# Masking attention scores on VectorE as it takes the row maxima, instead of by mask products on TensorE

**Trace summary.** One profiled execution on the slowest core, in us unless ns is written; L12 is line 12 of the kernel. 1 busy time (PEld: TensorE's weight loads), 2 busy tenths in 40 slices (PEclk: granted clock), 3 DMA queues, 4 the chain that ended last, 5 costly groups with the idle time before them and its releaser, 6 DMA issues.

```text
span 242.6 us, 7145 instructions
## 1 busy us (share of the span) xinstructions
PE 232.8 (96%) x2579; PEld 178.8 (74%) x2604; DVE 202.7 (84%) x480; ACT 163.7 (67%) x316; POOL 79.9 (33%) x135
## 2 busy tenths in 40 slices
PE   6699999899999999999999999999999999999995
PEld 2665459776778779788787797887888888865474
DVE  3878779996889999999999999998999537268793
ACT  2567785446879888889788788898898500344660
POOL 8144577000023524344335243443354000300320
PEclk9799999999999999999999999999999999999999
DMA  6999992103011025034141160251424150000005
GB/s 212 241 392 311 179 174 54 35 3 87 3 43 47 1 53 120 6 83 87 38 100 35 46 127 0 77 97 33 99 41 89 32 57 0 3 0 0 3 1 173
DMA packets 43128, 19.30 MB, mean 80 GB/s; under 512 B 33820, under 2 KB 42856, under 8 KB 42856
## 3 DMA queue, kind: packets, MB, share of 16 engines
q1 hardware_dynamic: 41912, 17.91, 33.1%
q10 hardware_dynamic: 1200, 1.18, 1.4%
HBM read 7.55 MB, written 1.05 MB: 35 GB/s over the span
## 4 chain that ended last, share of the span: by engine, by line
PE 86%; DVE 7%; DMA 2%; ACT 1%; issue 1%; ACTq 0%; DVEq 0%
PE bank L1139 15%; PE bank L949 12%; PE bank L900 11%; PE bank L1212 9%; PE bank L1130 8%; PE bank L1129 5%; PE bank L1152 4%; PE bank L1153 4%; PE bank L1154 4%; PE bank L1057 3%; PE bank L1131 3%; DMA cT<-in_L_ffn_w_dram 2%; PE bank L907 2%; PE bank L1087 1%; DVE X L735 1%
## 5 line engine op out<-in xcount | busy, mean ns | idle before, releaser
L550 ACT ACTIVATE prob<-bank,nmax 128x384 f32<-128x384 f32 (+3 forms) x128 | 62.3, 527 | 9.0 <-DVE nmax L794 7.6
L803 DVE TENSOR_TENSOR pT_lo<-bank,pT_hi 128x512 f16<-128x512 f32 x80 | 54.9, 686 | 2.6 <-ACT pT_hi L556 1.8
L556 ACT CAST pT_hi<-bank 128x512 f16<-128x512 f32 x80 | 46.8, 585 | 10.3 <-PE bank L1139 9.8
L1139 PE MATMUL bank<-ident,prob 128*128 128x128 f32 x320 | 50.5, 280 | 0.0
L415 POOL TENSOR_TENSOR cst<-craw,rsum 128x256 f32<-128x256 f32 x30 | 18.4, 614 | 86.4 <-DVE craw L812 86.4
L1152 PE MATMUL bank<-lat,pT_hi 128*128 128x65 bf16 x320 | 37.7, 193 | 0.2 <-DVE pT_lo L803 0.2
L1153 PE MATMUL bank<-lat,pT_hi 128*128 128x64 bf16 x320 | 37.8, 195 | 0.0
L1130 PE MATMUL bank<-latT_lo,wqo 128*128 128x384 bf16 (+3 forms) x128 | 36.6, 299 | 1.2
L1154 PE MATMUL bank<-lat,pT_lo 128*128 128x65 bf16 x320 | 37.5, 192 | 0.0
L794 DVE TENSOR_REDUCE nmax<-bank 128x1 f32<-128x512 f32 (+1 forms) x48 | 32.8, 684 | 1.9 <-PE bank L1131 1.9
L1152 PEld LDWEIGHTS bank<-lat,pT_hi 128*128 128x128 f16 x320 | 30.1, 96 | 5.2 <-issue 0.7
(11 more groups left out here) (168 smaller groups left out, 458.4 us busy)
## 6 DMA issues: line engine op xcount, KB each, us to landing
wqo<-stage SPq DMA_DIRECT2D x64, 64.0 KB, 2.0
wqo<-in_L_attn_W_o_dram SPq DMA_DIRECT2D x2, 1024.0 KB, 6.6
wqo<-in_L_attn_W_q_dram SPq DMA_DIRECT2D x1, 2048.0 KB, 13.2
out_dram<-X SPq DMA_DIRECT2D x8, 128.0 KB, 1.8
X<-in_L_attn_x_dram ACTq DMA_DIRECT2D x1, 512.0 KB, 7.0
cT<-in_L_attn_W_uk_dram SPq DMA_DIRECT2D x1, 512.0 KB, 16.3
cT<-in_L_attn_W_uv_dram SPq DMA_DIRECT2D x1, 512.0 KB, 11.6
cT<-in_L_ffn_w_dram SPq DMA_DIRECT2D x1, 384.0 KB, 5.5
```

The lines of the kernel that those rows point to most:

```text
L550: last = nc.scalar.activation(prob[:, u % 2, cols], bank[SCORE_BANK[u]][:, cols], ACT.Exp, bias=nmax[:, u, n:n + 1])
L556: nc.scalar.copy(pT_hi[:, j % 2, :], bank[3 + j % 2][:, :]).then_inc(pThi_ready, 1)
L803: nc.vector.tensor_tensor(pT_lo[:, j % 2, :], bank[3 + j % 2][:, :], pT_hi[:, j % 2, :], ALU.subtract).then_inc(pTlo_ready, 1)
L1139: last = nc.tensor.transpose(bank[3 + j % 2][:, blk(k)], prob[:, j % 2, blk(k)], ident[:, :])
```

**Starting point.**

- time, median of 3 runs: 243.08 us (242.68 to 243.48)
- time of the profiled execution: 244.38 us
- its span: 242.6 us
- TensorE (PE) busy: 232.8 us, 96%
- VectorE (DVE) busy: 202.7 us, 84%
- ScalarE (ACT) busy: 163.7 us, 67%
- GpSimd (POOL) busy: 79.9 us, 33%
- chain that ended last: PE 86%, DVE 7%, DMA 2%
- score maxima (L794, L798): 32.8 + 24.0 us busy
- mask products (L1131): 128, 26.4 us busy, 219 ns each

**Computes.**

```python
latents = x @ W_down.T
keys = latents @ W_uk.T
values = latents @ W_uv.T
q = (x @ W_q.T).reshape(b, s, h, dh).transpose(0, 2, 1, 3)
...
scores = jnp.einsum('bhqd,bhkd->bhqk', q, k) / jnp.sqrt(jnp.float32(dh))
causal = jnp.tril(jnp.ones((s, s), dtype=bool))
scores = jnp.where(causal, scores, -jnp.inf)
attn = jax.nn.softmax(scores, axis=-1)
ctx = jnp.einsum('bhqk,bhkd->bhqd', attn, v)
...
return ctx @ W_o.T
```

**Patch.** The causal mask becomes a strip of 512 columns, zero but for the last 128. VectorE adds it to each block of scores in PSUM and writes the negated masked scores back there, while the same operation takes their minimum, which is the negated maximum. The exponential then scales its input by -1. TensorE's mask products go, and a unit of two equal blocks takes two operations where it took one. The sums are copied out with the contexts, and inverted from the copy once per head. VectorE's loop over the pairs is written out.

```diff
-        maskneg = sb("maskneg", [P, P], BF16)
+        maskneg = sb("maskneg", [P, SB * P], BF16)
...
-        craw = sb("craw", [P, B, SB, LAT], F32)
+        craw = sb("craw", [P, B, SB, LAT + 1], F32)
...
                     last = nc.scalar.activation(prob[:, u % 2, cols], bank[SCORE_BANK[u]][:, cols], ACT.Exp,
-                                                bias=nmax[:, u, n:n + 1])
+                                                bias=nmax[:, u, n:n + 1], scale=-1.0)
...
                 src = bank[SCORE_BANK[u]]
-                if len({q for _, q, _ in parts}) == 1:
-                    last = nc.vector.tensor_reduce(nmax[:, u, 0:len(parts)], src[:, :].rearrange("p (a n) -> p a n", a=len(parts)),
-                                                   AX.X, ALU.max, negate=True)
-                else:
-                    for n, (b, q, at) in enumerate(parts):
-                        last = nc.vector.tensor_reduce(nmax[:, u, n:n + 1], src[:, at:at + P * (q + 1)], AX.X, ALU.max, negate=True)
+                for n, (b, q, at) in enumerate(parts):
+
+                    last = nc.vector.tensor_tensor_reduce(
+                        out=src[:, at:at + P * (q + 1)], in0=src[:, at:at + P * (q + 1)], in1=maskneg[:, SEQ - P * (q + 1):SEQ],
+                        scale=-1.0, scalar=FAR, op0=ALU.add, op1=ALU.min, accum_out=nmax[:, u, n:n + 1])
...
-                nc.vector.reciprocal(rsum[:, b, :], src[:, :, LAT]).then_inc(rsum_ready, 1)
-                nc.vector.tensor_copy(craw[:, b, :, :], src[:, :, 0:LAT]).then_inc(ctx_free, 1)
+                nc.vector.tensor_copy(craw[:, b, :, :], src).then_inc(ctx_free, 1)
+
+            def invert_sums(i, side):
+
+                dve.wait_ge(ctx_free, i * (2 * B) + (side * B + 2 * B))
+                nc.vector.reciprocal(rsum[:, :, :], craw[:, :, :, LAT]).then_inc(rsum_ready, B)
...
                 if queries and j in (1, 3):
                     split_queries(i + 1, j // 2)
+                if j and unit == LAST_UNIT[-1]:
+                    invert_sums(i, side)
...
-            with dve.Fori(0, NP - 1) as i:
+
+            for i in range(NP - 1):
                 for j in range(1, UNITS + 1):
                     attention_step(i, j)
...
                     mm(dst[:, cols], queries_of, latT_hi[:, keys], start=True, stop=False)
-                    mm(dst[:, cols], queries_of, latT_lo[:, keys], start=False, stop=False)
-                    last = mm(dst[:, cols][:, P * q:], identb[:, :], maskneg[:, :], start=False, stop=True)
+                    last = mm(dst[:, cols], queries_of, latT_lo[:, keys], start=False, stop=True)
```

More of the change, by code:

```diff
@@ L58, in bass_macaron_moe_mla_moe @@
     HUGE = 1.5e38
+    FAR = 3.4e38
     HEAD_UNITS = [[(0, 2, 0), (0, 0, 3 * P)], [(0, 3, 0)], [(0, 1, 0), (1, 1, 2 * P)],
@@ L350, in _ @@
                                     base=0, pattern=[[1, P]], channel_multiplier=-1)
-            nc.gpsimd.affine_select(out=maskneg[:, :], in_=maskneg[:, :], compare_op=ALU.is_ge, fill=-1e30,
+            nc.gpsimd.affine_select(out=maskneg[:, SEQ - P:SEQ], in_=maskneg[:, SEQ - P:SEQ], compare_op=ALU.is_ge, fill=-1e30,
                                     base=0, pattern=[[-1, P]], channel_multiplier=1)
@@ L414, in divide_context @@
                     pool.wait_ge(ctx_free, i * (2 * B) + (side * B + B + b + 1))
-                    nc.gpsimd.tensor_tensor(cst[:, b, :, :], craw[:, b, :, :],
+                    nc.gpsimd.tensor_tensor(cst[:, b, :, :], craw[:, b, :, 0:LAT],
                                             rsum[:, b, :].unsqueeze(2).to_broadcast([P, SB, LAT]), ALU.mult).then_inc(cst_ready, 1)
@@ L789, in row_max @@
                 u = j % UNITS
+                dve.wait_ge(const_step, 2)
                 dve.wait_ge(s_ps, i * UNITS + (j + 1))
```

**Outcome.** Run time stayed within half a per cent, down by 0.32%.

The change makes the kernel faster by a third of a per cent: 242.55 us (242.26 to 247.43, median of 20 runs) against 243.26 us, a ratio of 0.9968 with a 95% interval of 0.9956 to 0.9981. That is 0.7 us, where 4 us lost were forecast. One execution after (247.43 us, mean granted clock 0.979) is left out of the ratio, and the profiled execution of before took 1.1 us more than its kernel's median, with a mean granted clock of 0.97 in its first 60 us where that of after had 1.00, so that most of the 2.0 us between the two profiled spans (242.6 and 240.6 us) is not the change's.

The account below looks back on a forecast made before the run. VectorE was taken to bound the kernel after the change: 15.0 us per pair plus 1.4 for delivered minima makes 16.4, with waiting 16.8, 0.6 more than before. Eight pairs lose 4 to 5 us, giving 247 us, range 238.5 to 256.

Parts of the forecast that it names:

- TensorE's need falls by 0.88 us per pair of heads, to 15.3: TensorE, attention heads: dropping 16 mask products of about 0.055 us per pair, worth 7 us if nothing else bound.
- VectorE's minima are dearer because each result has to be delivered: VectorE's masked minima: delivery assumed as dear as the four-element inversion, 0.09 us; sixteen make 1.4 us per pair.
- The small terms that were to cancel: VectorE, per pair: two inversions saved (0.09 us each) against about 0.07 us paid twice for splitting one maximum into two operations.
- VectorE's work then exceeds TensorE's old pace: Attention heads: VectorE needs 16.4 us per pair against the old 16.2 us period; eight pairs lose 4 to 5 us.
- the 0.4 us of waiting that the prediction allowed: VectorE, per pair: a little waiting raises its 16.4 us to 16.8, 0.6 more than before.
- If the minimum costs what the maximum cost: Strongest opposing case: VectorE stays at 15.0 us, pair falls to 15.5, kernel takes 237.5 us; chance of faster 0.24.
- The sum over a pair: VectorE's work per pair: ten splits 6.0, two query splits 1.2, four context copies with inversions 1.6, maxima 6.2: 15.0 us.
- TensorE and VectorE are both almost full, by busy time: Attention heads, 80 to 180 us: TensorE busy 99.0 of 100 us, VectorE 95.2; which sets the pace is the question.

**Why the prediction was wrong.**

The forecast was 247 us, 4 us slower; measured were 242.55 us against 243.26, 0.7 us faster. The main cause of the measured outcome is that VectorE and TensorE were nearly tied before: the mask products' time came off TensorE, but VectorE's own work gave back almost all of it. The tie shows in eight of a pair's ten steps, those in which no queries are made: without mask products and with VectorE's old work they took 12.16 us; without them and with half of VectorE's work on the low parts of the probabilities left out 11.47 us, which with their thirteen mask products of 0.055 us makes about 12.2 us for TensorE before (an estimate). With the mask products left out and nothing put in their place the kernel took 240.7 us, so TensorE's relief brings 2.4 us at VectorE's old load. The masked minima cost 2.7 us: two kernels without mask products and with VectorE's loop written out, one with plain maxima and one with masked minima, took 240.46 and 243.14 us, and the same two with the new sums took 239.8 (two executions) and 242.5 us at a granted clock of 1.00. With that half of the low parts left out and TensorE's work unaltered, the changed kernel fell to 235.96 us: it is VectorE that holds it. Copying the sums with the contexts and inverting them once per head brings about 0.6 us (243.14 us without it, 242.55 with it), and the written-out loop 0.25 us or nothing. In one chain of kernels that is 243.08 us before, 240.7 without mask products, 240.5 with the loop written out, 243.1 with the masked minima, 242.55 with the new sums. So the whole gain is what the new sums bring: relief and price of the mask cancel.

- *TensorE's need falls by 0.88 us per pair of heads, to 15.3.* Right. With half of VectorE's low parts left out, so that VectorE no longer held it, the changed kernel took 15.31 us per pair and 235.96 us in all.
- *VectorE's minima are dearer because each result has to be delivered, 0.09 us sixteen times per pair, 1.4 us.* This is the step that failed. The delivery exists: the profile shows 128 reads of the accumulator, 141 ns each, one behind each masked minimum. The Trainium skill, "VectorE: DVE Perf Modes", section "Two Vector instructions with no wait between them", says that an operation that also writes out its accumulator is two instructions. The trace agrees on that. But the read starts together with the operation behind it. A 512-wide masked minimum took 0.60 us from start to start, just as the plain maximum. Only short blocks cost more: 0.72 for 0.66 where a block of 384 and one of 128 share a bank, and 0.72 for 0.60 where two of 256 do. That makes 0.48 us per pair, a third of what I had set. The small terms that were to cancel did not: two operations in place of one cost 0.12 us each time instead of 0.07 (this is in the 0.48), and inverting the sums half as often saved VectorE nothing, because the copies became wider (0.34 us for 0.31) and the inversions longer (0.12 for 0.09).
- *VectorE's work then exceeds TensorE's old pace, so the kernel slows.* It did not: VectorE's sum is 15.0 + 0.5 = 15.5 us and not 16.4, and the pair took 16.1 us where it had taken 16.2. The direction hung on that one term. With it at its measured size, and the 0.4 us of waiting that the prediction allowed, the same sum gives 15.9 us per pair and about 240.5 us: the right direction, but 2 us too fast.
- *If the minimum costs what the maximum cost, the pair falls to 15.5 us and the kernel to 237.5.* This was wrong as well, by 3 us. Plain maxima without mask products gave 240.7 us and a pair of 15.9. The sum over a pair hid that its work comes in two stretches with different limits. In the short one, two steps in which queries are made, VectorE's low parts are not the limit: it took 3.94 us before, 3.77 without mask products, 3.84 after the change, and 3.84 still with half of the low parts left out. In the eight steps between, they are: 12.27 us after the change, 11.47 with half of them. Without mask products, VectorE lost about 0.5 us in gaps at the ends of those eight steps, which the sum over a pair doesn't have either.
- *TensorE and VectorE are both almost full, by busy time, and the mask products' 0.88 us per pair lie on the path.* They did only in part, and TensorE's busy time could not tell: after the change it is 99.0 of 100 us again, while its weight loads wait 9.9 us for VectorE's low parts and the distances between its matmuls' starts are 4.8 us longer in sum than usual. Before, those were 0.4 and 0.2 us; these rows tell the two cases apart.

What stays open: why inverting once per head brings 0.6 us, when by start-to-start times it takes as much of VectorE as the two inversions did. A part of the 0.6 us may not be the sums': in the profiles TensorE's loads stand still once, at 77 us, for 0.9 us with the old sums and for 0.3 after the change, and no cause is shown. The last pair, where no queries are made, went against the trend (from the last query split to the first product of a context with its inverted sums 19.79 us before, 20.10 after), which fits VectorE as its limit but was not tried apart.

**What to carry to other kernels.**

When two engines are within a few per cent of each other, do not price a move of work by the relief alone: the other engine's headroom caps it, and the price there comes off. Here 2.4 us of a possible 7 were within reach, and the price was 2.7. Sum each engine's start-to-start times by stretch and not over a whole period. Before trusting that TensorE is full, look at the waits of its weight loads for a sign, and at the starts of its matmuls for the size. Here the move alone gained nothing (243.14 us); the gain came with a second edit, to the sums.

**What was not expected of the hardware.**

A VectorE operation that writes 512 columns back to PSUM and delivers a minimum held the engine 0.60 us, as long as a reduction that writes nothing back. The read of the accumulator (141 ns) overlapped the next operation fully behind a 512-wide one. A 128-wide masked minimum behind another's read held it 0.25 us (128.21 to 128.46 after the change), where the plain maximum of that width held it 0.20 us, as VectorE's timeline of before shows (123.4 to 132.1 us):

```profile
123.25 0.28 DVE L798 TENSOR_REDUCE nmax<-bank 128x1 f32<-128x128 f32 x1
123.45 0.17 DVE L811 RECIPROCAL rsum<-bank 128x4 f32<-128x4 f32 x1
```

Whether the read or the writing back makes those 0.05 us was not tried.
